# A graph-attention kernel whose row factor goes through memory instead of through transposes

**Profiler page.** How to read it: one execution, slowest core, us unless ns; L and a number is a source line. 1 busy time by engine, 2 the same in 40 slices (tenths; PEclk the granted TensorE clock), 3 DMA queues, 4 the chain that set the end, 5 groups by cost and what they waited for, 6 DMA issues and landing times.

```text
span 164.0 us, 3386 instructions
## 1 busy us (share of the span) xinstructions
PE 154.4 (94%) x1349; PEld 152.9 (93%) x1349; DVE 138.2 (84%) x253; ACT 108.2 (66%) x158; POOL 60.7 (37%) x43
## 2 busy tenths in 40 slices
PE   7989999999999999999999999999999999999900
PEld 7979999999999999999999999999999999999900
DVE  1849978999989988999889988999889448997880
ACT  3189869869958499449948598549949866050350
POOL 2435030453462606371453516280454026312220
PEclk9999999999999999999999999999999999999985
DMA  5999999999999994499709992599311000300321
GB/s 164 316 412 425 425 422 416 418 418 420 428 412 367 421 420 184 143 401 420 318 6 342 416 418 110 178 402 424 152 56 76 0 0 2 132 0 0 134 93 41
DMA packets 7794, 42.32 MB, mean 258 GB/s; under 512 B 864, under 2 KB 1504, under 8 KB 3808
## 3 DMA queue, kind: packets, MB, share of 16 engines
q1 hardware_dynamic: 7776, 42.08, 64.5%
HBM read 37.88 MB, written 4.19 MB: 257 GB/s over the span
## 4 chain that ended last, share of the span: by engine, by line
PE 91%; DVE 4%; ACT 2%; issue 1%; DVEq 0%
PE acc L717 67%; PE prep L693 8%; PE prep L682 4%; PE acc L757 4%; PE g_row L709 4%; DVE xn L609 1%; PE prep L700 1%; DVE num L589 1%; DVE hT L595 1%; PE prep L702 1%; DVE y L602 1%; ACT y L397 1%; PE prep L717 1%; ACT wh L315 1%; DVE rden L593 0%
## 5 line engine op out<-in xcount | busy, mean ns | idle before, releaser
L717 PE MATMUL acc<-v,weights 128*128 128x129 f32 x1008 | 118.6, 275 | 0.0
L717 PEld LDWEIGHTS acc<-v,weights 128*128 128x128 f32 x1008 | 115.4, 192 | 0.5 <-issue 0.2
L481 DVE SCALAR_TENSOR_TENSOR weights<-g_row,q_col,edges 128x1024 f32<-128x1024 f32 x63 | 78.1, 1273 | 4.1 <-PE g_row L709 4.0
L338 ACT ACTIVATE edges<-adj_cols 128x2048 bf16<-128x2048 int32 x31 | 59.0, 1907 | 24.4 <-DVE weights L481 22.4
L248 POOL TENSOR_TENSOR v<-wh,b_col 128x1032 f32<-128x1032 f32 (+2 forms) x9 | 15.4, 1720 | 40.4 <-ACT b_col L332 40.4
L254 POOL TENSOR_TENSOR y<-num,rden 128x1024 f32<-128x1024 f32 x7 | 13.3, 1896 | 23.6 <-DVE rden L505 23.6
L260 POOL TENSOR_TENSOR res<-ey,xs 128x1024 f32<-128x1024 f32 x7 | 16.5, 2356 | 14.0 <-DVE ey L509 14.0
L243 POOL TENSOR_TENSOR rstd<-var,neg_half 128x8 f32<-128x8 f32 (+1 forms) x9 | 13.5, 1503 | 14.6 <-DVE var L443 14.2
L454 DVE SCALAR_TENSOR_TENSOR xn<-xs,stats,rstd 128x128 f32<-128x128 f32 x64 | 18.0, 340 | 0.3 <-POOL rstd L243 0.3
L693 PE MATMUL prep<-w_all,hT 128*128 128x130 f32 x128 | 15.9, 276 | 0.1
L693 PEld LDWEIGHTS prep<-w_all,hT 128*128 128x128 f32 x128 | 15.0, 191 | 0.4 <-ACT hT L300 0.3
(11 more groups left out here) (52 smaller groups left out, 78.8 us busy)
## 6 DMA issues: line engine op xcount, KB each, us to landing
adj_cols<-in_adj_turned SPq DMA_DIRECT2D x31, 1024.0 KB, 13.0
xs<-in_x SPq DMA_DIRECT2D x7, 512.0 KB, 5.8
out<-res SPq DMA_DIRECT2D x7, 512.0 KB, 3.0
adj_cols<-in_adj_turned SPq DMA_DIRECT2D x2, 512.0 KB, 6.6
xs<-in_x SPq DMA_DIRECT2D x2, 256.0 KB, 2.9
out<-xn SPq DMA_DIRECT2D x2, 192.0 KB, 3.1
w_all<-in_params SPq DMA_DIRECT2D x1, 129.0 KB, 3.7
out<-xn SPq DMA_DIRECT2D x2, 64.0 KB, 3.8
```

The source lines that it names most:

```text
L338: nc.scalar.activation(edges[:, 2 * c:2 * c + 2], adj_cols[:, slot], ACT.Relu, scale=LARGE).then_inc(edges_ready, 1)
L481: nc.vector.scalar_tensor_tensor(weights[:, jt], g_row[:, :], q_col[:, n % 2, jt:jt + 1], edges[:, jt], ALU.max, ALU.min).then_inc(weighte ...
L717: return nc.tensor.matmul(bank_of(i, n), weights[:, jt, i * P:(i + 1) * P], v[:, n % 2, jt], start=jt == 0 and (i % 3 == 0 or alone), stop ...
```

**Old kernel.**

| what | value |
|---|---|
| time, median of 3 | 165.36 us |
| profiled execution, own time / span | 165.9 us / 164.0 us |
| TensorE busy | 154.4 us (94%) |
| VectorE busy | 138.2 us (84%) |
| ScalarE busy | 108.2 us (66%) |
| GpSimd busy | 60.7 us (37%) |
| share of the chain that ended last, TensorE | 91% |
| DMA traffic over the span | 42.32 MB, mean 258 GB/s |

**Task.**

```python
h  = relu(layernorm(x))
Wh = h @ W.T
si, sj = Wh @ a1, Wh @ a2
e  = leaky_relu(si[:, :, None] + sj[:, None, :], 0.2)
attention = softmax(where(adj > 0, e, -9e15), axis=-1)
out = x + elu(attention @ Wh)
```

**Patch.** From batch 2 on, `fill_g` is not called. `turn_factor` transposes `g_col` once into 8 x 128, ScalarE copies that to SBUF, SyncE writes it as one row of 1,024 to memory, waits, reads it back broadcast to 128 partitions into `g_wide`, waits again, and only then issues the next loads; ScalarE copies `g_wide` into `g_row`. On TensorE the projection moves behind the first source tile. On ScalarE the drains come ahead of the marks of edges. On VectorE `score_maxima` moves ahead of the first half of the normalisation. Batches 0 and 1 keep `fill_g` and their order.

```diff
+            def spread_factor(n):
+                sp.wait_ge(g_turned_ready, n - SPREAD + 1)
+                sp.dma_start(g_rows[n].rearrange("o (t p) -> (o t) p", p=P), g_turned[:, :]).then_inc(g_written, 16)
+                sp.wait_ge(g_written, 16 * (n - SPREAD + 1))
+                sp.wait_ge(g_filled, n)
+                sp.dma_start(g_wide[:, :], g_rows[n].to_broadcast([P, N])).then_inc(g_spread, 16)
+                sp.wait_ge(g_spread, 16 * (n - SPREAD + 1))
...
             for n in range(BATCHES):
+                if SPREAD <= n + 1 < BATCHES:
+                    spread_factor(n + 1)
                 if n + 3 < BATCHES:
                     load_x(n + 3)
...
+            def drain_turned(n):
+                act.wait_ge(g_turn_filled, n - SPREAD + 1)
+                wait(act, g_written, 16 * (n - SPREAD))
+                nc.scalar.activation(g_turned[:, :], prep[0][0:TILES, 0:P], ACT.Copy).then_inc(g_turned_ready, 1)
+
+            def copy_factor(n):
+                act.wait_ge(g_spread, 16 * (n - SPREAD + 1))
+                act.wait_ge(weighted, TILES * n)
+                nc.scalar.activation(g_row[:, :], g_wide[:, :], ACT.Copy).then_inc(g_filled, 1)
...
-            for n in range(BATCHES):
-                if n < LAST:
-                    mark_edges(n + 1, 0)
-                    if n > 0:
-                        prepare(n + 1)
-                    mark_edges(n + 1, 1)
-                    if n > 0:
-                        for i in range(len(WH_FILLS)):
-                            drain_wh(n + 1, i)
-                        exp_factors(n + 1)
-                if n > 0:
-                    exp_of_negative_part(n - 1)
-                if n < LAST:
-                    exp_shifted(n + 1)
-                    drain_sum(n + 1)
-                    mark_edges(n + 1, 2)
-                    mark_edges(n + 1, 3)
...
+            for n in range(1, LAST):
+                prepare(n + 1)
+                for i in range(len(WH_FILLS)):
+                    drain_wh(n + 1, i)
+                exp_factors(n + 1)
+                negative_part(n - 1)
+                drain_turned(n + 1)
+                exp_of_negative_part(n - 1)
+                mark_edges(n + 1, 0)
+                exp_shifted(n + 1)
+                drain_sum(n + 1)
+                mark_edges(n + 1, 1)
+                copy_factor(n + 1)
+                mark_edges(n + 1, 2)
+                mark_edges(n + 1, 3)
...
                 edge_weights(n, 4)
+                if n < LAST:
+                    score_maxima(n + 1)
                 if n + 2 < BATCHES:
                     dve.wait_ge(rstd_ready, n + 4)
                     xn_free(n + 2)
                     normalise(n + 2, 0)
                 edge_weights(n, 5)
-                if n < LAST:
-                    score_maxima(n + 1)
...
+            def turn_factor(n):
+                pe.wait_ge(factors_ready, n + 1)
+                pe.wait_ge(drained, DRAINS * (n + 1))
+                nc.tensor.transpose(prep[0][0:TILES, 0:P], g_col[:, :], ident[:, :]).then_inc(g_turn_filled, 1)
...
+            for n in range(1, LAST):
+                fill_hT(n + 1, 0)
+                fill_hT(n + 1, 1)
                 sum_source(n, 0)
...
+                for i in range(len(WH_FILLS)):
+                    fill_wh(n + 1, i)
+                sum_source(n, 1)
+                turn_factor(n + 1)
+                sum_source(n, 2)
+                fill_m(n + 1)
+                for jt in range(3, STREAMED):
+                    sum_source(n, jt)
                 finish_tiles(n)
```

More of the change, by code:

```diff
@@ L12, with graph_attention_kernel @@
 AX = mybir.AxisListType
-def graph_attention_kernel(nc, x, adj, adj_turned, params, out):
+def graph_attention_kernel(nc, x, adj, adj_turned, params, g_rows, out):
     BATCHES, P, TILES, D = x.shape
@@ L37, in graph_attention_kernel @@
     LAST = BATCHES - 1
+    SPREAD = 2
     STREAMED = TILES - 2
@@ L71, in graph_attention_kernel @@
         g_col = sb("g_col", [P, TILES])
+        g_wide = sb("g_wide", [P, N])
+        g_turned = sb("g_turned", [TILES, P])
         tiny_row = sb("tiny_row", [P, 2, NW])
@@ L106, in graph_attention_kernel @@
         g_filled, v_ready = sem("g_filled"), sem("v_ready")
+        g_written, g_spread = sem("g_written"), sem("g_spread")
+        g_turn_filled, g_turned_ready = sem("g_turn_filled"), sem("g_turned_ready")
         g_head_filled, head_weighted = sem("g_head_filled"), sem("head_weighted")
@@ L339, in mark_edges, with negative_part, exp_of_negative_part @@
                                      scale=LARGE).then_inc(edges_ready, 1)
-            def exp_of_negative_part(n):
+            def negative_part(n):
                 act.wait_ge(y_ready, n + 1)
                 nc.scalar.activation(ey[:, :], y[:, :], ACT.Relu, scale=-1.0).then_inc(neg_ready, 1)
+            def exp_of_negative_part(n):
                 act.wait_ge(neg_ready, n + 1)
@@ L375, in _ @@
             exp_factors(1)
-            for n in range(BATCHES):
-                if n < LAST:
-                    mark_edges(n + 1, 0)
-                    if n > 0:
-                        prepare(n + 1)
-                    mark_edges(n + 1, 1)
-                    if n > 0:
-                        for i in range(len(WH_FILLS)):
-                            drain_wh(n + 1, i)
-                        exp_factors(n + 1)
-                if n > 0:
-                    exp_of_negative_part(n - 1)
-                if n < LAST:
-                    exp_shifted(n + 1)
-                    drain_sum(n + 1)
-                    mark_edges(n + 1, 2)
-                    mark_edges(n + 1, 3)
+            mark_edges(1, 0)
+            mark_edges(1, 1)
+            exp_shifted(1)
+            drain_sum(1)
+            mark_edges(1, 2)
+            mark_edges(1, 3)
+            for n in range(1, LAST):
[13 more added lines that the diff above has]
+                mark_edges(n + 1, 3)
+            negative_part(LAST - 1)
+            exp_of_negative_part(LAST - 1)
             for k, (t0, t1) in enumerate(LAST_GROUPS):
@@ L680, in fill_hT @@
                 wait(pe, wh_ready if half else drained, n if half else DRAINS * n)
+                if not half:
+                    wait(pe, g_turned_ready, n - SPREAD)
                 for t in range(HT):
@@ L774, in _ @@
             warm(4)
[L775 to L778, removed]
-                sum_source(n, 0)
[L780 to L785, removed]
+            for jt in range(3):
+                sum_source(0, jt)
+            fill_hT(1, 0)
+            fill_hT(1, 1)
+            sum_source(0, 3)
+            for i in range(len(WH_FILLS)):
+                fill_wh(1, i)
+            sum_source(0, 4)
+            fill_m(1)
+            sum_source(0, 5)
+            fill_g(1)
+            finish_tiles(0)
+            for n in range(1, LAST):
+                fill_hT(n + 1, 0)
+                fill_hT(n + 1, 1)
+                sum_source(n, 0)
                 for i in range(len(WH_FILLS)):
                     fill_wh(n + 1, i)
[L788 to L796, removed]
+                sum_source(n, 1)
[4 more added lines that the diff above has]
+                    sum_source(n, jt)
                 finish_tiles(n)
             pe.wait_ge(smax_ready, 1)
+            pe.wait_ge(g_turned_ready, BATCHES - SPREAD)
             nc.tensor.transpose(prep[0][:, 0:P], smax_all[:, 0:1].to_broadcast([P, P]), ident[:, :]
@@ L858 @@
         args.append(nc.dram_tensor(f"in_{name}", value.shape, mybir.dt.from_np(value.dtype), kind="ExternalInput").ap())
+    args.append(nc.dram_tensor("g_rows", (batches, 1, nodes), FP32, kind="Internal").ap())
     args.append(nc.dram_tensor("out", rows.shape, FP32, kind="ExternalOutput").ap())
```

**Forecast.** TensorE was taken to bound the kernel at 18.16 us per batch; saving 6 x (0.87 - 0.11) = 4.6 us gives 160.8 us, and the DMA queue's loop takes back 2 to 3 us: 162.8 us, range 160.6 to 166.4.

**Outcome.** Change in run time: +2.3%.

The changed kernel took 168.78 us (median of 4 runs, 167.92 to 170.26) beside 165.23 us (164.72 to 165.55) for the kernel before on the same chip: ratio 1.0226, interval 1.0176 to 1.0277. It is slower. The profiled execution's span is 167.3 us after 164.0 us.

What follows compares the result with a forecast made beforehand.

Steps and rivals of the forecast that it cites:

- the size of that loop: DMA queue, per batch: 12.6 us bytes, 2 us write, 3.0 us spread, plus restart, about 18.2 us, above 17.4.
- TensorE loses eight transposes and gains one: TensorE from batch 2 on: 0.87 us of transposes go, 0.11 us comes, six batches, 4.6 us saved, 160.8 us if full.
- VectorE and ScalarE keep the new pace: VectorE, busy 16.80 of 18.16 us: its factor wait becomes a ScalarE copy of about 1.1 us, hidden behind 1.2 us ELU.
- The queue's loop is the tight place: DMA queue: loads wait for the round trip, which waits behind loads and store; loop about 18.2 us, above 17.4.
- Two or three batches have slack before the factor comes late: First two or three batches have slack; then the late factor makes ScalarE's work slip, giving back 2 to 3 us.
- The last batches recover, with no x left to load: Last batches on the DMA queue: with no x left to load, they recover; no size given.
- Strongest way to the other side: Round trip 7 us instead of 5: loop near 20 us, three or four batches 1.5 us longer than now, about 168 us.

**Why the prediction was wrong.**

It said 162.8 us, in a range from 160.6 to 166.4; the kernel took 168.78 us, 2.3% slower than before.

The main cause of the outcome: loads and round trip stand in one queue and wait for each other. The loads wait until the spread of 512 KB has landed, and the next 4 KB write waits until 5.24 MB of loads and store have drained. That loop takes about 19.1 us per batch, more than the 18.16 us that a batch took before, and TensorE, which would need only 17.4, waits for the factor. With nothing but the wait for the spread's landing taken out, so that the loads run behind it, the kernel took 161.57 us; with half of each adjacency load left out from batch 3 on it took 160.66 us.

The step that failed is the size of that loop. The prediction had it at 18.2 us and let it take back only part of the gain; it measured 19.1. What made the sum too small was above all the bytes: they were priced at 417 GB/s, the rate of a stretch of the kernel before (32.23 to 50.39 us) in which SyncE issued no store until 48.94. The next 4.3 us of the same trace, with the store in the queue, moved 372 GB/s (last number) at a DMA share just as high (1.01):

```profile
48.94 0.34 SPq L199 DMA_DIRECT2D out<-res  x1
48.90:53.20 4.30, 4.30 (x41) 4.30 (x41) 4.27 (x9) 3.47 (x6) 0.76 (x2) 1.00 1.01 372
```

At that rate the bytes would be 14.1 us instead of 12.6 (an estimate); they took 13.9.

Point by point:

- *TensorE loses eight transposes and gains one, 0.76 us in each of six batches, which gives 160.8 us if it stays full.* Right: batches of 17.4 us, 160.66 us with half of the loads left out and 161.57 us with all of them.
- *VectorE and ScalarE keep the new pace.* Right: in both of these runs TensorE is full in the steady batches, with the copy of the factor in place. The new order of the programs by itself took 165.00 us beside 165.02: nothing.
- *The queue's loop is the tight place.* Right as a mechanism; its sum failed. It was 18.2 us: 12.6 for the bytes, 2 for the write, 3.0 for the spread, which leaves 0.6 for the restart. Measured in one batch: traffic 13.9, write 0.5 behind it, spread 3.7, restart 1.0, together 19.1; from landing to landing of the spread the loops took 19.1, 19.9, 19.0 and 19.3 us. So the bytes were too small by 1.3 us, the spread by 0.7 and the restart (from the landing to the first data of the next load) by 0.4, and the write was too large by 1.5, since most of it ran beside the traffic. The traffic moved 420 GB/s until 75 us and 305 in its last 4 us, where the last loads and the store stand; there packets of 8 KB took some 560 to 600 ns (75.0 to 76.5) that had taken 309. What slowed them isn't shown. Below 18.16 a loop gives back part of a gain; above it every batch loses, so an error of 5% in this one sum turned the sign.
- *Two or three batches have slack before the factor comes late.* Two had: batches 1 and 2 took 17.4 us. Only the first round trip found the queue all but empty (its write took 1.7 us); the second write took 3.9, and TensorE waited in batch 3. What was not seen: behind a late factor VectorE makes two or three weights tiles before it has copied the banks that TensorE needs free, 4.7 us from the copied factor to the next full run of matmuls. Copying the banks earlier left the time at 168.65 us, since the queue still set the pace.
- *The last batches recover, with no x left to load.* They didn't: that loop took 19.3 us, though its traffic was 1.0 us shorter. Its write landed some 2 us after the traffic had ended: seven of its eight packets of 512 bytes had started by 135.77, the eighth started at 136.45, just as an instruction fetch, a packet of 16 KB of another DMA queue, ended (135.59 to 136.46), and the landing followed 1.2 us later. The prediction had no such term.
- *Strongest way to the other side: a longer round trip, a loop near 20 us and about 168 us.* That is what happened by its time and by its loop, but not for its reason: the round trip itself, free of the queue, took 1.2 + 3.3 us; the traffic of 13.9 us and the restart of 1.0 filled the loop.

The Trainium skill's page "DMA: Bandwidth & Descriptors", in the section "Queues, rings and completion order", says that each DMA engine consumes the descriptors of a ring in order. The traces agree: the same 4 KB write landed in 1.2 us on an empty queue and in 3.0 to 6.3 us behind loads.

**What to carry to other kernels.**

Where a small dependent transfer shares a queue with bulk loads, write the queue's loop as a sum of its own, restart and landing included, and hold it against the period of the bottleneck engine. Take the rate for its bytes from a stretch in which loads and stores run together, as they do in the loop (here 372 GB/s, and 417 with next to no store). If the loop is near the period, expect the sign of the change to hang on it. Ask of every wait on a landing which of the transfers behind it really need it; here the loads did not need the spread to land, and issuing them behind it was worth 7 us. When the chain shows a slow transfer, look at what the DMA engines did meanwhile before blaming its latency.

**What the runs showed of the hardware that was not expected.**

The spread, which reads one row of 4 KB for 128 partitions, moved its 524 KB in the windows from 61 to 64 us at 258, 209 and 57 GB/s with a DMA share of 0.72, 0.80 and 0.14: about 316 GB/s at full share (the sum of the three, 524, over the sum of the shares, 1.66), where loads of adjacency run at 426 GB/s with a share of 1.06, about 400.

On an empty or all but empty queue a write of 4 KB to memory landed in 1.2 to 1.7 us, but for the last round trip. The Trainium skill's page "DMA: Bandwidth & Descriptors", in "Anatomy of one DMA", gives about 2 us as the fixed cost of a transfer on GpSimd's path; these writes, issued from SyncE, stayed below it.

In the last round trip the write took 2.5 us with half of the loads left out and 2.8 us with the loads right behind the spread. In both, seven of its eight packets started within 0.1 us, and the eighth at 127.30 and 127.65, beside an instruction fetch (a packet of 16 KB of another DMA queue) that ran from 126.44 to 127.32 and from 126.53 to 127.66; in the changed kernel it was the same (136.45 beside 135.59 to 136.46). The trace doesn't say on which DMA engine a packet ran, so that the eighth stood behind the fetch is inferred from these times and not shown.
